# Cross attention of sixteen heads: shift by quarters, maxima and scores in another order, reciprocal in halves, product on GpSimd

## The edit

The negated maxima are written to two columns of each head, 32 partitions apart, so that four products of 32 rows add the shift of two tiles of keys (`add_shift`); the last tile of each item takes 64 rows with ones in one quarter and zeros in the next (`add_last_shift`). In `item`, the maxima's product of round 1 now stands before the shift of tiles 0 and 1, and that of round 3 before the shift of tiles 2 and 3. The reciprocal is made in two halves of 256 columns at two places of VectorE's order. The product with it (`divide`) is made on GpSimd, for item n-2 after the sums of item n. The output projection uses another bank, and the last one is made in two parts.

```diff
     HEADS = (slice(0, DH0), slice(DH0, P))
+    QUARTERS = [slice(32 * r, 32 * r + 32) for r in range(4)]
     with ExitStack() as ctx:
...
         ones, ones16 = sb("x0_ones", [P, DH0]), sb("x0_ones16", [P, P], BF16)
+        once16 = sb("x0_once16", [P, P], BF16)
         attended = sb("attended", [P, PAIRS, SEQ])
...
                 nc.gpsimd.memset(shift[:, :, :], 0.0).then_inc(sem("x0_constants"), 1)
+                nc.gpsimd.memset(once16[:, :], 1.0).then_inc(sem("x0_constants"), 1)
+                pool.wait_ge(sem("x0_constants"), 4)
+                for at in QUARTERS[1::2]:
+                    nc.gpsimd.memset(once16[at, :], 0.0).then_inc(sem("x0_constants"), 1)
...
+                def divide(n):
+                    pool.wait_ge(sem("sums_inverted"), 2 * n + 2)
+                    pool.wait_ge(sem("out_kept"), n + 1)
+                    if n >= PAIRS:
+                        pool.wait_ge(sem("x0_projected"), 1)
+                    nc.gpsimd.tensor_tensor(attended[:, n % PAIRS, :], weighed[:, n % 2, :], inverse[:, :], ALU.mult
+                                            ).then_inc(sem("attended_ready"), 1)
                 def narrow_keys(b, j):
...
                         narrow_keys(b, j)
+                        if b and j == 1:
+                            divide(PAIRS * b - 1)
                     for n in range(PAIRS * b, PAIRS * b + PAIRS):
                         add_probs(n)
+                        if n > PAIRS * b + 1:
+                            divide(n - 2)
+                    divide(PAIRS * b + PAIRS - 2)
+                divide(ITEMS - 1)
...
                     if n >= 1:
-                        act.wait_ge(sem("sums_inverted"), n)
+                        act.wait_ge(sem("sums_inverted"), 2 * n)
                     a(sum_rows[:, :], bank[:, TURN, :], ACT.Copy).then_inc(sem("sums_kept"), 1)
...
                     dve.wait_ge(sem("max_taken"), ROUNDS * (n + 1))
-                    dve.wait_ge(sem("x0_constants"), 3)
+                    dve.wait_ge(sem("x0_constants"), 6)
                     if n:
                         dve.wait_ge(sem("shift_turned"), n)
-                    v.tensor_reduce(shift[:, :, :].rearrange("p q (h c) -> p h q c", h=2)[:, :, :, 0],
-                                    peaks[:, :, :, :], AX.X, ALU.max, negate=True).then_inc(sem("shift_ready"), 1)
-                def divide(n):
-                    if n:
-                        dve.wait_ge(sem("attended_ready"), n)
-                    dve.wait_ge(sem("sums_kept"), n + 1)
-                    v.reciprocal(inverse[:, :], sum_rows[:, :]).then_inc(sem("sums_inverted"), 1)
-                    dve.wait_ge(sem("sums_inverted"), n + 1)
-                    dve.wait_ge(sem("out_kept"), n + 1)
-                    if n >= PAIRS:
-                        dve.wait_ge(sem("x0_projected"), 1)
-                    v.tensor_tensor(attended[:, n % PAIRS, :], weighed[:, n % 2, :], inverse[:, :], ALU.mult
-                                    ).then_inc(sem("attended_ready"), 1)
+                    rows = shift[:, :, :].rearrange("p q (h r c) -> p r h q c", h=2, r=2)
+                    for r in range(2):
+                        v.tensor_reduce(rows[:, r, :, :, 0], peaks[:, :, :, :], AX.X, ALU.max, negate=True
+                                        ).then_inc(sem("shift_ready"), 1)
+                def invert(n, half):
+                    at = slice(half * SEQ // 2, (half + 1) * SEQ // 2)
+                    if half == 0:
+                        dve.wait_ge(sem("sums_kept"), n + 1)
+                        if n:
+                            dve.wait_ge(sem("attended_ready"), n)
+                    v.reciprocal(inverse[:, at], sum_rows[:, at]).then_inc(sem("sums_inverted"), 1)
...
                     dve.wait_ge(sem("x0_projected"), b + 1)
-                    v.tensor_tensor(s.x[:, b, :], s.x[:, b, :], bank[:, OUT, :], ALU.add
+                    v.tensor_tensor(s.x[:, b, :], s.x[:, b, :], bank[:, MAX + 1, :], ALU.add
                                     ).then_inc(sem("x0_added"), 1)
...
                     else:
-                        divide(PAIRS * b - 1)
+                        invert(PAIRS * b - 1, 0)
+                        invert(PAIRS * b - 1, 1)
                     for x in range(first + 2, first + 12):
                         keep(x)
+                    if b:
+                        add_projection(b - 1)
                     for n in range(KT):
-                        if b and n == 1:
-                            add_projection(b - 1)
                         keep(first + 12 + n)
...
                         if n < PAIRS * b + PAIRS - 1:
-                            for r in range(ROUNDS):
+                            for r in range(QT):
                                 take_max(n + 1, r)
+                        if n > PAIRS * b + 1:
+                            invert(n - 2, 1)
+                        if n < PAIRS * b + PAIRS - 1:
+                            take_max(n + 1, QT)
                             write_shift(n + 1)
                         if n > PAIRS * b:
-                            divide(n - 1)
-                divide(ITEMS - 1)
+                            invert(n - 1, 0)
+                    invert(PAIRS * b + PAIRS - 2, 1)
+                invert(ITEMS - 1, 0)
+                invert(ITEMS - 1, 1)
                 add_projection(BATCH - 1)
...
                     norm_rows(s, pe, k0 + 2 + b, SEQ)
-                pe.wait_ge(sem("x0_constants"), 3)
+                pe.wait_ge(sem("x0_constants"), 6)
                 pe.wait_ge(sem("x0_weights_loaded"), 48)
+                pe.wait_ge(sem("wo0_loaded"), 16)
...
                     b, j = n // PAIRS, n % PAIRS
+                    if n >= PAIRS and j == 0 and r == 0:
+                        pe.wait_ge(sem("x0_added"), n // PAIRS)
                     if n and r == 0 or r:
...
-                    pe.wait_ge(sem("shift_ready"), n + 1)
+                    pe.wait_ge(sem("shift_ready"), 2 * n + 2)
                     if n >= 2:
...
-                def add_shift(n, kt):
-                    t = KT * n + kt
-                    w, at0 = widths[kt], 2 * (t % 2)
+                def add_shift(n, first):
                     pe.wait_ge(sem("shift_kept"), n + 1)
+                    for r in range(2):
+                        at0 = 2 * ((KT * n + first + r) % 2)
+                        for hh in range(2):
+                            at = QUARTERS[2 * hh + r]
+                            ins = mm(bank[:, at0 + hh, :], ones16[at, :], shift_t[at, :], start=False, stop=True)
+                        ins.then_inc(sem("scored"), 1)
+                def add_last_shift(n):
+                    kt = KT - 1
+                    w, at0 = widths[kt], 2 * ((KT * n + kt) % 2)
                     for hh, at in enumerate(HEADS):
-                        ins = mm(bank[0:w, at0 + hh, :], ones16[at, 0:w], shift_t[at, :], start=False, stop=True)
+                        ins = mm(bank[0:w, at0 + hh, :], once16[at, 0:w], shift_t[at, :], start=False, stop=True)
                     ins.then_inc(sem("scored"), 1)
...
                             pe.wait_ge(sem("out_kept"), n)
-                        if n and j == 0:
-                            pe.wait_ge(sem("x0_added"), n // PAIRS)
                     pe.wait_ge(sem("probs_ready"), KT * n + kt + 1)
...
-                def project_out(b):
-                    pe.wait_ge(sem("out_kept"), PAIRS * (b + 1))
-                    pe.wait_ge(sem("wo0_loaded"), 16)
-                    for j in range(PAIRS):
+                def project_out(b, pairs):
+                    for j in pairs:
                         pe.wait_ge(sem("attended_ready"), PAIRS * b + j + 1)
-                        ins = mm(bank[:, OUT, :], wo[:, j, :], attended[:, j, :], start=j == 0, stop=j == PAIRS - 1)
-                    ins.then_inc(sem("x0_projected"), 1)
+                        ins = mm(bank[:, MAX + 1, :], wo[:, j, :], attended[:, j, :], start=j == 0, stop=j == PAIRS - 1)
+                    if pairs[-1] == PAIRS - 1:
+                        ins.then_inc(sem("x0_projected"), 1)
...
                     score(n, 1)
-                    add_shift(n, 0)
-                    add_shift(n, 1)
                     if not last:
                         score_max(n + 1, 1)
+                    add_shift(n, 0)
                     if not first:
...
                     score(n, 2)
-                    add_shift(n, 2)
                     score(n, 3)
-                    add_shift(n, 3)
                     if not last:
                         score_max(n + 1, 3)
+                    add_shift(n, 2)
                     weigh(n, 0)
...
                     score(n, 4)
-                    add_shift(n, 4)
+                    add_last_shift(n)
                     weigh(n, 2)
...
                     if b:
-                        project_out(b - 1)
+                        pe.wait_ge(sem("act_kept"), act_kept[first + 12])
```

(5 more changed lines are left out.)

## What the kernel has to compute

```python
x = layer_norm(image_embeds, ln1_g, ln1_b)
l = layer_norm(latents, ln2_g, ln2_b)
q = l @ Wq
kv = jnp.concatenate([x, l], axis=1) @ Wkv
k, v = jnp.split(kv, 2, axis=-1)
# to heads of 64, then
w = jnp.einsum('bhqd,bhkd->bhqk', q * scale, k * scale)
w = jax.nn.softmax(w.astype(jnp.float32), axis=-1)
out = jnp.einsum('bhqk,bhkd->bhqd', w, v)
return out.transpose(0, 2, 1, 3).reshape(B, S_lat, INNER) @ Wo
```

## Where the time went without the edit

| | |
|---|---|
| median of 3 runs | 788.59 us (786.73 to 795.79) |
| profiled execution | 786.46 us, its span 784.8 us |
| granted clock of TensorE, mean of the span | 0.856 (1.00 from 90 to 360 us) |
| TensorE busy | 619.1 us (79%) |
| VectorE, ScalarE, GpSimd busy | 510.4, 246.6, 248.2 us |
| in the stretch 300 to 330 us: TensorE, VectorE, ScalarE, GpSimd busy | 28.11, 21.05, 15.09, 20.49 of 30 us |
| an exponential of 128x1024 (L607) | 1.02 us |
| a product of f32 weights with 512 columns (L841), two passes of | 0.43 us between starts |

### Profiler output for the unedited kernel

The page is one execution under the profiler, slowest core; times in us unless marked ns, Lnnn a source line. Parts: engine busy times, 40 slices in busy tenths (PEclk is TensorE's granted clock), DMA queues, the critical chain, the costliest instruction groups (busy, mean ns, idle before and its releaser), DMA issues. The chain is left out here.

```text
span 784.8 us, 7504 instructions
## 1 busy us (share of the span) xinstructions
PE 619.1 (79%) x2659; PEld 334.4 (43%) x2659; DVE 510.4 (65%) x973; ACT 246.6 (31%) x343; POOL 248.2 (32%) x205
## 2 busy tenths in 40 slices
PE   4548889999998999998673688716365898989997
PEld 3416423333343332332633348303242796658843
DVE  5663276677446577665687366999999833282790
ACT  2101424544550545552261266900000014450000
POOL 3400227676730676764000300010000000435790
PEclk8677999999999999999796596957756559599999
DMA  7000000000000000000000000000000005000000
GB/s 188 11 1 0 1 0 1 1 1 1 0 1 1 0 1 2 1 1 0 1 0 0 1 0 1 0 0 0 1 0 0 0 1 161 21 1 1 1 0 27
DMA packets 12506, 8.42 MB, mean 11 GB/s; under 512 B 4075, under 2 KB 11445, under 8 KB 12469
## 3 DMA queue, kind: packets, MB, share of 16 engines
q1 hardware_dynamic: 11045, 7.26, 3.4%
q10 hardware_dynamic: 1040, 0.52, 0.2%
q0 software_dynamic: 384, 0.17, 0.1%
HBM read 7.42 MB, written 0.52 MB: 10 GB/s over the span
## 5 line engine op out<-in xcount | busy, mean ns | idle before, releaser
L690 DVE TENSOR_REDUCE peaks<-bank 128x2 f32<-128x1024 f32 (+1 forms) x80 | 91.0, 1138 | 61.9 <-PE bank L815 39.1
L607 ACT ACTIVATE probs<-bank 128x1024 f32<-128x1024 f32 (+1 forms) x80 | 80.1, 1022 | 57.0 <-PE bank L849 56.0
L1724 PE MATMUL bank<-dr_asked,identity 128*128 128x256 f32 x96 | 46.5, 653 | 52.0 <-DVE dr_asked L1526 52.0
L841 PE MATMUL bank<-queries,keys 64*128 64x512 f32 (+1 forms) x320 | 80.2, 596 | 0.0
L861 PE MATMUL bank<-probs,values 128*64 128x512 f32 (+1 forms) x320 | 78.8, 607 | 0.0
L561 POOL TENSOR_TENSOR prob_sums<-prob_sums,probs 128x1024 f32<-128x1024 f32 x32 | 75.4, 2357 | 9.7 <-ACT probs L607 7.9
L705 DVE RECIPROCAL sum_inverse<-sum_rows 128x512 f32<-128x512 f32 x16 | 53.5, 3347 | 15.9 <-ACT sum_rows L619 15.9
L558 POOL TENSOR_TENSOR prob_sums<-probs 128x1024 f32<-128x1024 f32 x16 | 37.6, 2348 | 82.0 <-ACT probs L607 82.0
L1724 PEld LDWEIGHTS bank<-dr_asked,identity 128*128 128x128 f32 x96 | 26.4, 282 | 71.6 <-DVE dr_asked L1526 36.4
L1998 POOL MEMSET order<- 128x1 f32 x8 | 0.8, 98 | 161.4 <-POOLq L1820 161.0
L564 POOL TENSOR_TENSOR prob_sums<-prob_sums,probs 77x1024 f32<-77x1024 f32 x16 | 37.5, 2346 | 6.8 <-ACT probs L607 6.5
(11 more groups left out here) (392 smaller groups left out, 1245.9 us busy)
## 6 DMA issues: line engine op xcount, KB each, us to landing
x_wkv<-in_L_xattn_Wkv SPq DMA_DIRECT2D x2, 512.0 KB, 6.2
rt_raw<-in_L_ffn_rt_gate SPq DMA_DIRECT2D x1, 1024.0 KB, 6.5
rt_raw<-in_L_ffn_rt_up SPq DMA_DIRECT2D x1, 1024.0 KB, 9.0
x_rows<-in_x ACTq DMA_DIRECT2D x1, 512.0 KB, 4.0
x_wq<-in_L_xattn_Wq SPq DMA_DIRECT2D x1, 512.0 KB, 3.6
x_wo<-in_L_xattn_Wo SPq DMA_DIRECT2D x1, 512.0 KB, 8.3
ffn_w<-in_L_ffn_w SPq DMA_DIRECT2D x2, 256.0 KB, 5.8
out<-out_rows SPq DMA_DIRECT2D x2, 256.0 KB, 2.6
```

Source lines behind the costliest of these rows:

```text
L607: a(probs[0:w, n % 2, kt, :, :], bank[0:w, at:at + 2, :], ACT.Exp).then_inc(sem("probs_ready"), 1)
L690: v.tensor_reduce(target, source, AX.X, ALU.max).then_inc(sem("max_taken"), 1)
L841: mm(bank[0:w, at0 + hh, :], keys[at, j, kt * P:kt * P + w], queries[at, j, :], start=True, stop=False)
L1724: ins = mm(sums[:, token * width:(token + GROUP) * width], s.identity[:, :], rhs, start=d == 0, stop=d == DH - 1)
```

## On the chip

The kernel now needs 6.7% more time.

The changed kernel takes 843.88 us (839.29 to 845.51 in 4 runs) beside 788.81 us for the kernel before: ratio 1.067, 95% interval 1.059 to 1.075. The forecast was 807 us, 795 to 820. The profiled execution took 843.53 us, its span 841.8 us, at a mean granted clock of 0.817 (before 0.856).

The account below looks back on a forecast made before the run. A ring of waits through GpSimd's product, VectorE's reciprocal and first maxima, and TensorE's shift was to bound it: +24 us in the ring's steps, -8 in others, +3.5 at the end, sum +19, so 808; predicted 807 us, range 795 to 820.

Parts of the forecast that it names:

- a ring of waits: Between pairs of heads, VectorE, GpSimd and TensorE wait on each other in a circle: 3.0 us more a pair, +24 in all.
- Where it holds: The ring holds in four of the steps between the eight pairs of a batch: 2 x 4 x 3.0 = +24 us.
- The length of such a step: One turn of the ring, from pair to pair, takes 16.9 us, 3.0 more than a pair takes now.
- the sum round the ring: Exponentials 2.5, sums with waits 9.8, product 1.2, half a reciprocal 1.7, maximum 1.2, passes and hand-overs 0.5: 16.9 us.
- the 0.4 us of waiting between the sums: GpSimd's waiting between its four sums of 2.35 us, counted within the 9.8 us of the ring.
- The gain of the other steps: Steps outside the ring give back about 4 us a batch, -8; alone the savings bring a pair to about 12.3 us.
- The end of the stage: After GpSimd's last sum, products, reciprocals and the projection stand in a row, some 12.5 us: +3.5.
- The shift by quarters: On TensorE, packing the shift into quarters saves two passes of some 0.21 us a pair.
- the case for a gain, an open ring and 768 us: VectorE's wait for the product is met in time; 14 steps gain 1.5 us each; faster by over 1%: 0.10.

## Afterwards

### Why the prediction was wrong, and where it was right

**The main cause was named rightly: a ring of waits that the change closes.** VectorE inverts the sums of pair n-1 into the one buffer that GpSimd reads for its product of pair n-2; GpSimd makes this product only behind its five tiles of sums for pair n; VectorE takes the first maxima of pair n+2 behind that reciprocal; TensorE waits for those maxima before it adds the shift of pair n+1, which releases the exponentials and so the next sums. The profile after shows VectorE idle for 75.0 us until the product and TensorE for 37.3 us until the maxima. With a second buffer for the inverse sums, and every instruction in its place, the kernel took 782.66 us instead of 843.88, and the steps of 20 us from one pair of heads to the next became 12.56.

**Where it holds was right.** Four steps in each batch of eight pairs were forecast; the trace after has steps of 11.6 to 13.1 us six times and of 18.6 to 20.2 us eight times.

**The length of such a step was right as long as the clock stays up.** 16.9 us were forecast, from two exponentials, four sums with their waits, the product, half a reciprocal, a maximum and the passes between. With 19 dummy products added in TensorE's wait in each of these steps, the clock stays at 1.00 and the step is 17.04. The terms fit as well: in that step the first sum starts 2.08 us behind the first exponential (2.5 in the forecast) and the four sums with their waits take 9.96 (9.8); the product, estimated at 1.2 us as half a sum, took 1.26. With GpSimd's product moved ahead of the last of its sums, the steps in which the clock stays at 1.00 take 14.74 us, which is 2.30 less, or one sum.

**The step that failed is the sum round the ring: its passes on TensorE were priced at full clock.** TensorE waits 4.31 us in each turn. Within 1 us of the end of this wait, ahead of it or behind it, the granted clock fell from 1.00 to 0.50, the 1.2 GHz level, for 6.8 us in seven of the eight slow steps and for 3.4 us in the eighth. In one of the seven, four weighing passes took 1.98 us instead of 1.08 and eight score passes 3.56 us instead of 1.93; the third exponential, which stands behind them, started 7.54 us behind the end of the wait instead of 4.45, and so the step was 3.09 us longer, 20.13 instead of 17.04. In the forecast's terms this is mainly the 0.4 us of waiting between the sums, which became 3.09 here. In the mean a slow step took 19.9 us. Filling the wait with dummy products brought the kernel from 843.88 to 818.41 us, 25.5 us less; 22.8 of them lie in the eight steps, and the forecast had nothing for them. With them its 807 us would have been 830; the other 14 us are the smaller terms below. The Trainium skill has this under "TensorE: Matmul & The Clock Gate", section "HAM oscillation — how this bites in real kernels": a loop in which TensorE waits in every turn pays the slow start in every turn, and not once. The trace agrees: all eight slow steps have such a stretch, and behind one wait of 4.31 us the granted clock read 0.58, 0.50, 0.50 and 0.72 in four stretches of 2 us.

**The gain of the other steps was taken too large.** A step of 12.3 us and 8 us in all were forecast for the six steps outside the ring; four of them are 12.56 us, and the six together gave back 3.1 us. Two of the three in each batch were never 13.85 us before (12.11 and 13.05), since their pairs had no reciprocal ahead yet. The first step of the second batch became longer, 13.07 us for 12.11; the granted clock stood at 0.50 for its first 2.6 us.

**The end of the stage was taken too small.** Two products, a reciprocal, a third product, another reciprocal and the projection in a row were forecast to take 12.5 us from the last sum on, 3.5 more than before. They took 13.7, against 8.9 before, and from the last turned shift to the end the difference is 5.0 us. The last two passes of the projection took 2.07 us, at the lower clock; the two passes ahead of them took 1.12. The second buffer returns 0.8 us of the end, as 27.0 us are left of 27.8.

**The shift by quarters works as forecast, and the case for a gain, an open ring and 768 us, did not come.** At full clock four products of 32 rows, which serve two tiles of keys, take 0.40 us together; two of 64 rows, which served one, took 0.38 before. The Trainium skill, "TensorEngine Tiling (Array Packing)", section "Tiling Modes", has four tiles of 32 rows at work at once; the trace agrees. The ring was not open: 13 of VectorE's waits ahead of a reciprocal were ended by the product. Nor is the order of maxima and shift the cause: with this order alone undone the kernel took 835.28 us, and with the second buffer, which leaves the order and the products of 32 rows in place, it took 782.66.

**Left open:** 2.4 us ahead of the stage's first pair and 3.5 us behind the stage. The five traces with the change or most of it do the same up to the first pair, and reach its turned shift at 109.8 to 111.7 us (109.2 before), so most of the 2.4 us is a difference between executions. The rest of the kernel behind the stage is 2.0 to 6.3 us longer than before in all five traces with the change or most of it, the one with two buffers too (417.6 against 413.4 us), so this is not the ring. The one trace of the kernel before is of its fastest execution (786.46 us of 786.46 to 795.79), and how much of the 3.5 us is such spread stays open.

### What to carry to other kernels

When work moves to another engine, follow each buffer that it reads back to the engine that writes it: a single buffer, with its reader at the end of a long list in one engine's order and its writer at the head of another's, can close a ring, and its period is the sum of all that stands on it. Compare that sum with the present step before the saved busy time is counted; here a second buffer of 2 KB a partition was worth 61 us, while all that the change saves was worth 6. Then look at how long the waits leave TensorE idle: this ring cost nearly twice what its durations alone gave (48.3 us in the eight steps, and 25.5 at full clock), since each turn ran for 3.4 to 6.8 us at half clock.

### What the runs showed of the hardware

Useless work made the kernel faster: 152 bf16 products (34.2 us of busy time) in TensorE's waits took 25.5 us off the time, with the chain of waits unchanged.

The length of the wait alone does not settle the clock. In one slow step of the changed kernel it read 1.00 through 4.31 us of idleness and fell as TensorE resumed. In three of the eight it fell 0.1 to 0.8 us before the end of the wait, and in the last wait of the kernel with two buffers for the inverse sums it fell some 2 us into the idle stretch. That wait, in stretches of 2 us (length, TensorE's busy time and instructions, granted clock, share and rate of the DMA engines):

```profile
357.00:359.00 2.00, 0.94 (x2) 1.00 0.00 0
359.00:361.00 2.00, 0.00 (x0) 0.72 0.00 0
361.00:363.00 2.00, 0.68 (x1) 0.50 0.00 0
```

And with GpSimd's product ahead of its last sum, a wait of 2.01 us was followed by full clock in three steps, 14.7 us long, and by 3.4 us of half clock in five, 16.3 to 16.4 us long.

The first pass behind a wait need not be the slow one. In one of these five steps the maxima's product and the weighing passes right behind the wait still took 0.39 and 1.08 us, and only the scores 2 us later took 3.51. In the changed kernel the maxima's product right behind the wait took 0.61 us in three of the eight slow steps and 0.39 in five.
